# Layer 0 attention of a four-layer kernel: storing the q and k parts once and copying them on the load

## The chip, the cores and the metric

The kernel runs on one core of a Trainium2 chip. The metric is the device time of one launch in microseconds (us), lower is better. Of the kernel before there are three timed runs: 2794.5, 2803.77 and 2810.71 us, median 2803.77. The profiled execution is the one of 2810.71 us; its trace spans 2809.4 us.

## The reference

The model has four layers, each an attention and a feed-forward block on `x` (16 batches of 128 x 256). The change is in the attention of layer 0 alone. There, for each of the 16 batches, 128 channels and 256 positions are split into 16 query heads of 8 channels and 4 key heads of 8 channels; each key head serves four query heads:

```python
x = x + tanh(g_xattn[0]) * L0_xattn(layernorm(x), ctx_2048, Wq, bq, Wk, bk, Wv, bv, Wo, bo)
# inside, per batch: q, k with bias and rotary embedding; scores = q.k / sqrt(8);
# softmax over 256 keys; weighted sum of v; output projection with Wo, bo
...
```

The other three layers and the feed-forward blocks follow in order; the next one needs the finished `x`.

## The kernel before

TensorE multiplies in bf16 here, so each float32 value of q and k is written as the sum of three bf16 parts, called hi, mid and lo. A float32-like product takes the six products hi·hi, hi·mid, hi·lo, mid·hi, mid·mid and lo·hi. They are made in one matmul by stacking: rows 64 to 111 of a q stack hold six blocks of 8 rows (q parts hi, hi, hi, mid, mid, lo), and the same rows of a k stack hold k parts in an order in which every pair of blocks is one of the six products. `TERMS = ((0, 3, 0), (1, 2, 3), (2, 1, 5))` says: part 0 three times from block 0, part 1 twice from block 3, part 2 once at block 5.

The parts are computed with (channel, head) on the partitions, 128 rows for q and 32 for k. The stack needs 8 channel rows per block with (head, position) along the row, 4096 columns for q and 1024 for k. That turn is made by a trip through DRAM: `sp_store_queries` and `sp_store_keys` (L819 to L827, through `sp_store_part` at L813) write the parts to `l0_q_parts` and `l0_k_parts`, and `sp_load_stacks` (L829 to L835) reads them back. The store already writes every copy, so in DRAM there are 48 whole rows, and each load is one DMA of 48 rows: 8192 B a row for q (384 KB), 2048 B for k (96 KB).

All of these DMAs are issued by SP's sequencer, in program order, on one queue. For batch b + 3 (loop at L845) it stores q in three DMAs as hi, mid and lo become ready, then k in three, waits until the stack buffer is free (`shifted`, L831), waits for the landing of the stores (L832, L834) and loads. There are three stack buffers in rotation.

TensorE's order is written out in `pe_program`. One batch is 8 steps u, each with two score groups (`pe_scores`, L342, 16 groups per batch), one group of scores again with the row maximum added (`pe_shifted_scores`, L364), and pieces of the batch before (`pe_weigh` L379, turns, projection) and of the batch three ahead (`pe_queries`, `pe_keys`). The scores run 24 groups ahead of the shifted ones (`AHEAD`), so the first score group of batch n, which waits for both stacks of batch n (L334, L335), stands in the middle of batch n - 2, at its fifth step. VectorE reduces each score group to its row maxima (`dve_max`, L532), two banks in turn; ScalarE takes the exponentials (L679). In the same step VectorE also splits the maxima (L540 to L546), normalises (L555, L560) and rotates the next queries (L503 to L506) before it comes to the maxima of that step.

Of the kernel before, what the change touches and what calls it, by code (L numbers as in the profile page):

```python
# [8 lines left out]
BF16 = mybir.dt.bfloat16  # L9
# [6 lines left out]
P = 128  # L16
NB = 16
# [14 lines left out]
TERMS = ((0, 3, 0), (1, 2, 3), (2, 1, 5))  # L32

H0, G0, HD0, T0 = 16, 4, 8, 256
# [14 lines left out]
EPS_RMS = 1e-6  # L49

COLS = 52800
A_AT, B_AT, WORK_AT = 8800, 22900, 34300


# [42 lines left out]
class Machine:  # L97


    def __init__(self, nc, A, out):  # L100
        self.nc, self.A, self.out = nc, A, out
        self.sbuf = nc.alloc_sbuf_tensor("sbuf", [P, COLS], F32).ap()
        self.psum = nc.alloc_psum_tensor("psum", [P, 8 * BANK], F32).ap()
# [86 lines left out]
class L0AttentionWeights:  # L190


    def __init__(self, m):
        self.m = m
        mem = self.mem = Arena(m.sbuf, B_AT, COLS)
        self.wo, self.bo = mem.f32(P), mem.f32(2)
# [27 lines left out]
def l0_attention(m):  # L224
    nc, A = m.nc, m.A
    pe, dve, act, pool, sp = nc.tensor, nc.vector, nc.scalar, nc.gpsimd, nc.sync
# [8 lines left out]
    qpart, kpart = ([early.bf16(3 * T0, rows).rearrange("p (i t) -> p i t", i=3) for _ in range(2)] for rows in (P, 32))  # L235
# [12 lines left out]
    k_stack = [a.bitcast(BF16) for a in k_raw]  # L248
# [3 lines left out]
    q_stack = [a.bitcast(BF16) for a in q_raw]  # L252
    if mem.at > COLS - 5508:
        raise RuntimeError("the stacks reach into the early columns")
    q_dram = m.dram("l0_q_parts", [NB, 48, H0 * T0], BF16)
    k_dram = m.dram("l0_k_parts", [NB, 48, G0 * T0], BF16)
    ffn = l0_ffn(m, Arena(m.sbuf, COLS - 5508, COLS), Arena(m.sbuf, q_at, q_at + 2200), Arena(m.sbuf, q_at + 2200, mem.at))

    q_out = [m.mark(f"tile_stored_{i}") for i in (0, 1)]
    k_out = [m.mark(f"tile_stored_{i}") for i in (2, 3)]  # L260
    q_in = [m.mark(f"rows_loaded_{i}") for i in (0, 1, 2)]
    k_in = [m.mark(f"rows_loaded_{i}") for i in (3, 4, 5)]
# [7 lines left out]
    q_hi, q_rest, q_mid, q_lo = (m.mark(f"q_{s}") for s in ("hi", "rest", "mid", "lo"))  # L270
    k_hi, k_rest, k_mid, k_lo = (m.mark(f"k_{s}") for s in ("hi", "rest", "mid", "lo"))
# [7 lines left out]
    STACK = 64  # L279
# [51 lines left out]
    def pe_scores(v):  # L331
        b, hp, c = v // 16, v // 2 % 8, v % 2
        if v % 16 == 0:
            pe.wait_ge(*q_in[b % 3].at(16 * (b // 3 + 1)))  # L334
            pe.wait_ge(*k_in[b % 3].at(16 * (b // 3 + 1)))  # L335
        if v >= 2:
            pe.wait_ge(*maxed.at(v - 1))
        q3 = q_stack[b % 3].rearrange("p (h t) -> p h t", h=H0)
        k3 = k_stack[b % 3].rearrange("p (g t) -> p g t", g=G0)
        for j in range(2):  # L340
            h = 2 * hp + j
            last = pe.matmul(score_bank[v % 2][:, j * T0:(j + 1) * T0], q3[0:STACK + 48, h, c * P:(c + 1) * P], k3[0:STACK + 48, h // 4, :], start=True, stop=True)  # L342
        last.then_inc(*scored.up())
# [301 lines left out]
    def act_queries_hi(b):  # L645
        act.wait_ge(*q_roped.at(b + 1))
        if b >= 2:
            act.wait_ge(*q_out[b % 2].at(48 * (b // 2)))
        act.activation(qpart[b % 2][:, 0], rope_room(b)[0], ACT.Copy).then_inc(*q_hi.up())

    def act_queries_mid(b):
# [3 lines left out]
    def act_keys_hi(b):  # L655
        act.wait_ge(*k_roped.at(b + 1))
        if b >= 2:
            act.wait_ge(*k_out[b % 2].at(48 * (b // 2)))
        act.activation(kpart[b % 2][:, 0], rope_room(b)[2][0:32], ACT.Copy).then_inc(*k_hi.up())

    def act_keys_mid(b):
# [148 lines left out]
        sp.wait_ge(*v_made.at(b - 2))  # L810
        sp.dma_start(ctx_t[b % 3], A["ctx_2048"][b]).then_inc(*ctx_in[b % 3].up(16))

    def sp_store_part(b, dram, part, blocks, heads, done):  # L813

        dst = dram[b].rearrange("(c d) (h t) -> c d h t", c=6, h=heads)[blocks].rearrange("n d h t -> (d h) n t")
        n = dst.shape[1]
        sp.dma_start(dst, part.unsqueeze(1).broadcast_to([part.shape[0], n, T0])).then_inc(*done.up(16))

    def sp_store_queries(b):  # L819
        for i, made, blocks in ((0, q_hi, slice(0, 3)), (1, q_mid, slice(3, 5)), (2, q_lo, slice(5, 6))):  # L820
            sp.wait_ge(*made.at(b + 1))
            sp_store_part(b, q_dram, qpart[b % 2][:, i], blocks, H0, q_out[b % 2])

    def sp_store_keys(b):
        for i, made, blocks in ((0, k_hi, slice(1, 6, 2)), (1, k_mid, slice(0, 5, 4)), (2, k_lo, slice(2, 3))):
            sp.wait_ge(*made.at(b + 1))
            sp_store_part(b, k_dram, kpart[b % 2][:, i], blocks, G0, k_out[b % 2])  # L827

    def sp_load_stacks(b):  # L829
        if b >= 3:  # L830
            sp.wait_ge(*shifted.at(8 * (b - 3) + 8))  # L831
        sp.wait_ge(*q_out[b % 2].at(48 * (b // 2 + 1)))  # L832
        sp.dma_start(q_stack[b % 3][STACK:STACK + 48], q_dram[b]).then_inc(*q_in[b % 3].up(16))
        sp.wait_ge(*k_out[b % 2].at(48 * (b // 2 + 1)))  # L834
        sp.dma_start(k_stack[b % 3][STACK:STACK + 48], k_dram[b]).then_inc(*k_in[b % 3].up(16))  # L835

    def sp_program():
        for b in range(3):
# [414 lines left out]
def l1_attention(m):  # L1253
    nc, A = m.nc, m.A
    pe, dve, act, pool, sp = nc.tensor, nc.vector, nc.scalar, nc.gpsimd, nc.sync
    w = m.l1_weights
    mem, low = Arena(m.sbuf, WORK_AT, COLS), Arena(m.sbuf, A_AT, B_AT)
    N = N2
# [2345 lines left out]
```

## Time and profile before

| | us |
|---|---|
| median of three runs | 2803.77 |
| lowest, highest run | 2794.5, 2810.71 |
| profiled execution | 2810.71 |
| its span | 2809.4 |
| attention of layer 0, from the start | about 289 |
| one batch in it, undisturbed | 18.0 |

A row of the timeline gives start, length, engine, source line, operation and what is written and read. "SPq" and "ACTq" are the issuing of a DMA by a sequencer, not the transfer. A window row gives for each engine the busy time and the count of instructions, then the granted clock of TensorE as a share of full speed, the mean busy share of the 16 DMA engines, and GB/s. Lines such as L342 are those of the kernel before. The traces write `l_q_parts` for `l0_q_parts` and its namesakes in later layers.

### The profile page before, as it was taken

What the parts mean: (1) busy time and instruction counts of PE and PEld (TensorE: products, weight loads), DVE (VectorE), ACT (ScalarE), POOL (GpSimd) and SP (SyncE); (2) the same over time, 40 slices, a digit from 0 to 9 for tenths busy, and PEclk for the clock granted to TensorE, in tenths of its full rate; (3) what the DMA queues carried; (4) which work ended last, traced back from release to release, by engine and by line L of the source; (5) the groups of instructions that cost most, each with busy time, mean ns of one, the idle gap of its engine ahead of it and who ended that gap; (6) DMA issues with size and microseconds to landing.
All of it is one profiled execution on the core that took longest, in us unless ns stands there. A gap on an engine that the chain in (4) does not pass through costs nothing.

```text
span 2809.4 us, 35322 instructions
## 1 busy us (share of the span) xinstructions
PE 2102.0 (75%) x12566; PEld 1381.9 (49%) x12566; DVE 1718.0 (61%) x3770; ACT 948.3 (34%) x2148; POOL 561.5 (20%) x627
## 2 busy tenths in 40 slices
PE   6888899999467777777668555554699999973853
PEld 3444365555255666655533333332466676651421
DVE  8888545443478777777742677775356666652344
ACT  3666411111144444544411233331244344431310
POOL 2222000000212111111010222210113333322164
PEclk8999999999678888888879677776899999986965
DMA  4532110000212122221010243111000000008568
GB/s 113 131 87 61 37 44 1 0 1 0 51 37 49 34 48 53 53 47 38 18 59 3 77 103 82 53 29 65 1 1 23 23 15 3 1 1 237 182 103 87
DMA packets 150669, 143.99 MB, mean 51 GB/s; under 512 B 82760, under 2 KB 129360, under 8 KB 146560
## 3 DMA queue, kind: packets, MB, share of 16 engines
q1 hardware_dynamic: 133504, 120.07, 17.1%
q0 software_dynamic: 9216, 16.82, 4.1%
q10 hardware_dynamic: 7776, 4.86, 0.5%
q8 instruction: 101, 1.65, 0.2%
q14 instruction: 72, 0.59, 0.1%
HBM read 102.86 MB, written 46.79 MB: 53 GB/s over the span
## 4 chain that ended last, share of the span: by engine, by line
PE 54%; DVE 30%; issue 5%; ACT 5%; DMA 3%; SPq 2%; POOL 1%; ACTq 0%; DVEq 0%
PE psum L981 8%; PE psum L1001 4%; PE psum L2769 4%; PE psum L1407 4%; PE psum L2695 3%; DVE sbuf L1516 2%; DVE sbuf L1514 2%; DVE sbuf L1512 2%; PE psum L379 2%; PE psum L1805 2%; DVE sbuf L532 2%; PE psum L2762 2%; PE psum L1381 2%; PE psum L1398 2%; PE psum L2744 2%
## 5 line engine op out<-in xcount | busy, mean ns | idle before, releaser
L1381 PE MATMUL psum<-sbuf 128*128 128x128 f32 x1024 | 157.4, 304 | 125.8 <-ACT sbuf L1626 77.8
L981 PE MATMUL psum<-sbuf 128*128 128x512 f32 (+1 forms) x544 | 246.7, 597 | 0.0
L1633 ACT ACTIVATE sbuf<-psum 128x1024 f32<-128x1024 f32 x128 | 131.0, 1023 | 320.0 <-PE psum L1381 320.0
L179 POOL TENSOR_TENSOR sbuf<-sbuf 128x1 f32<-128x1 f32 x128 | 74.0, 581 | 777.5 <-DVE sbuf L171 776.9
L1381 PEld LDWEIGHTS psum<-sbuf 128*128 128x128 f32 x1024 | 126.2, 156 | 141.8 <-ACT sbuf L1626 88.4
L532 DVE TENSOR_REDUCE sbuf<-psum 128x2 f32<-128x512 f32 x256 | 164.7, 684 | 32.0 <-PE psum L342 31.0
L3081 ACT ACTIVATE sbuf<-psum,sbuf 128x128 f32<-128x128 f32 x256 | 113.7, 454 | 188.4 <-DVE sbuf L2917 188.4
L1107 DVE SCALAR_TENSOR_TENSOR sbuf<-sbuf,psum 128x512 f32<-128x512 f32 (+1 forms) x68 | 46.8, 688 | 193.7 <-ACT sbuf L1170 193.7
L981 PEld LDWEIGHTS psum<-sbuf 128*128 128x128 f32 (+1 forms) x544 | 100.6, 188 | 106.4 <-issue 104.0
L1170 ACT ACTIVATE sbuf<-psum 128x512 f32<-128x512 f32 (+1 forms) x68 | 40.6, 597 | 310.1 <-PE psum L981 310.1
L679 ACT ACTIVATE sbuf<-psum 128x1024 f32<-128x1024 f32 x128 | 130.6, 1022 | 42.2 <-PE psum L364 35.3
L1626 ACT ACTIVATE sbuf<-psum,sbuf 128x128 f32<-128x128 f32 x512 | 138.7, 386 | 16.6 <-DVE sbuf L1522 16.6
L1522 DVE TENSOR_REDUCE sbuf<-psum 128x8 f32<-128x1024 f32 x64 | 78.1, 1220 | 95.2 <-PE psum L1373 95.1
L1681 POOL TENSOR_TENSOR sbuf<-sbuf 128x256 f32<-128x256 f32 x64 | 46.5, 727 | 428.8 <-DVE sbuf L1532 428.8
L1407 PE MATMUL psum<-sbuf 128*128 128x256 f32 x256 | 102.3, 586 | 36.8 <-DVE sbuf L1528 33.6
L1001 PE MATMUL psum<-sbuf 128*128 128x256 f32 (+1 forms) x544 | 129.2, 380 | 0.7 <-DVE sbuf L1112 0.7
L2695 PE MATMUL psum<-sbuf 128*128 128x256 f32 x512 | 121.9, 394 | 3.4 <-DVE sbuf L2875 1.9
L1512 DVE TENSOR_TENSOR sbuf<-psum,sbuf 128x1024 f32<-128x1024 f32 x64 | 77.9, 1217 | 74.3 <-PE psum L1373 73.6
L2769 PE MATMUL psum<-sbuf 128*128 128x256 f32 x512 | 121.5, 387 | 1.8 <-DVE sbuf L2931 1.8
L342 PE MATMUL psum<-sbuf 112*128 112x256 bf16 x512 | 104.9, 290 | 22.7 <-DVE sbuf L532 17.5
L3448 POOL DMA_INDIRECT sbuf<-l_slot_outputs,sbuf x96 | 92.3, 961 | 145.3 <-DMA l_slot_outputs<-sbuf 100.0
L1001 PEld LDWEIGHTS psum<-sbuf 128*128 128x128 f32 (+1 forms) x544 | 102.7, 190 | 37.5 <-issue 24.0
(368 smaller groups left out, 4700.9 us busy)
## 6 DMA issues: line engine op xcount, KB each, us to landing
sbuf<-in_l_gu_pairs SPq DMA_DIRECT2D x32, 384.0 KB, 7.6
sbuf<-l_q_parts SPq DMA_DIRECT2D x16, 384.0 KB
l_q_parts<-sbuf SPq DMA_DIRECT2D x64, 96.0 KB, 2.0
l_k_parts<-sbuf SPq DMA_DIRECT2D x64, 96.0 KB, 2.0
sbuf<-l_q_parts SPq DMA_DIRECT2D x32, 192.0 KB
sbuf<-l_k_parts SPq DMA_DIRECT2D x32, 192.0 KB
sbuf<-in_l_down_pairs SPq DMA_DIRECT2D x32, 192.0 KB, 8.4
sbuf<-l_q_parts SPq DMA_DIRECT2D x32, 128.0 KB
```

What stands on the lines that cost most here:

```text
L532: dve.tensor_reduce(top3[:, 2 * hp:2 * hp + 2, c], score_bank[v % 2].rearrange("p (j t) -> p j t", j=2), AXX, ALU.max, negate=True).then_i ...
L679: act.activation(e_t[u % 12], shift_bank[u % 2], ACT.Exp).then_inc(*exped.up())
L981: last = pe.matmul(up_bank[v % 2][0:M, n * BANK:(n + 1) * BANK], wn[:, k, fs], xt_t[blk % 2][:, k, :], start=(k == 0), stop=(k == KD - 1))
L1001: last = pe.matmul(acc[:, i * D:(i + 1) * D], h_t[v % 3][0:M, i * P:(i + 1) * P], w.proj[0:M, f, :], start=(f == 0 and i % 2 == 0), stop=( ...
L1381: last = pe.transpose(turn_bank[:, j * P:(j + 1) * P], d_t[u % 4][:, j * P:(j + 1) * P], m.ident)
L1407: last = pe.matmul(av_bank[:, 0:D], attn_t[0][:, j * P:(j + 1) * P], w.wo[:, j, :], start=(j == 0), stop=(j == 7))
L1512: dve.tensor_tensor(d3, s3, mask_t[b % 2].unsqueeze(1).broadcast_to([P, 8, S]), ALU.add).then_inc(*mask_used.up())
L1626: last = act.activation(d_t[u % 4][:, j * P:(j + 1) * P], score_bank[u % 2][:, j * P:(j + 1) * P], ACT.Identity, bias=max_t[u % 4][:, j:j ...
L1633: act.activation(e_t[u % 4], turn_bank, ACT.Exp).then_inc(*exped.up())
L2695: last = pe.matmul(q_bank[:, j * N:(j + 1) * N], w.wq[:, k, (4 * g + j) * P:(4 * g + j + 1) * P], xt_t[pair % 2][:, k, :], start=(k == 0), ...
L2769: last = pe.matmul(out_bank[:, 0:D], o_t[b % 2][:, h * P:(h + 1) * P], w.wo[:, h, :], start=(h == 0), stop=(h == H3 - 1))
L3081: last = act.activation(e_t[u % 3][:, j * P:(j + 1) * P], score_bank[:, j * P:(j + 1) * P], ACT.Exp, bias=mt[:, j:j + 1], scale=rq[:, lo + ...
```

## The change

Each part is now stored once, in one DMA for q (128 rows x 3 parts x 256 positions) and one for k, after the last of the three parts is ready. The DRAM tensors are laid out as part, row, position, each row of 256 positions followed by 32 unused elements (`PAD`), so a row is 512 B at a pitch of 576 B. The copying moves to the load: three DMAs for q, one for each entry of `TERMS` (24, 16 and 8 stack rows), in which the source is read three times, twice and once, and three for k, which read parts 0 to n - 1. The order of the k blocks changes to 0, 1, 2, 0, 1, 0; with q's 0, 0, 0, 1, 1, 2 they give the same six products. The counts that others wait for change with the number of DMAs: 16 for the stores instead of 48, and 48 for the loads instead of 16.

```diff
+PAD = 32
...
-    q_dram = m.dram("l0_q_parts", [NB, 48, H0 * T0], BF16)
-    k_dram = m.dram("l0_k_parts", [NB, 48, G0 * T0], BF16)
+    q_dram = m.dram("l0_q_parts", [NB, 3, P, T0 + PAD], BF16)[:, :, :, 0:T0]
+    k_dram = m.dram("l0_k_parts", [NB, 3, 32, T0 + PAD], BF16)[:, :, :, 0:T0]
...
-            pe.wait_ge(*q_in[b % 3].at(16 * (b // 3 + 1)))
-            pe.wait_ge(*k_in[b % 3].at(16 * (b // 3 + 1)))
+            pe.wait_ge(*q_in[b % 3].at(48 * (b // 3 + 1)))
+            pe.wait_ge(*k_in[b % 3].at(48 * (b // 3 + 1)))
...
     def sp_store_queries(b):
-        for i, made, blocks in ((0, q_hi, slice(0, 3)), (1, q_mid, slice(3, 5)), (2, q_lo, slice(5, 6))):
-            sp.wait_ge(*made.at(b + 1))
-            sp_store_part(b, q_dram, qpart[b % 2][:, i], blocks, H0, q_out[b % 2])
+        sp.wait_ge(*q_lo.at(b + 1))
+        sp.dma_start(q_dram[b].rearrange("i r t -> r i t"), qpart[b % 2]).then_inc(*q_out[b % 2].up(16))
...
     def sp_load_stacks(b):
         if b >= 3:
             sp.wait_ge(*shifted.at(8 * (b - 3) + 8))
-        sp.wait_ge(*q_out[b % 2].at(48 * (b // 2 + 1)))
-        sp.dma_start(q_stack[b % 3][STACK:STACK + 48], q_dram[b]).then_inc(*q_in[b % 3].up(16))
-        sp.wait_ge(*k_out[b % 2].at(48 * (b // 2 + 1)))
-        sp.dma_start(k_stack[b % 3][STACK:STACK + 48], k_dram[b]).then_inc(*k_in[b % 3].up(16))
+        sp.wait_ge(*q_out[b % 2].at(16 * (b // 2 + 1)))
+        for part, n, at in TERMS:
+            dst = q_stack[b % 3][STACK + HD0 * at:STACK + HD0 * (at + n)].rearrange("p (h t) -> p h t", h=H0)
+            sp.dma_start(dst, q_dram[b, part].rearrange("(d h) t -> d h t", d=HD0).unsqueeze(0).broadcast_to([n, HD0, H0, T0])).then_inc(*q_in[b % 3].up(16))
+        sp.wait_ge(*k_out[b % 2].at(16 * (b // 2 + 1)))
+        for part, n, at in TERMS:
+            dst = k_stack[b % 3][STACK + HD0 * at:STACK + HD0 * (at + n)].rearrange("p (h t) -> p h t", h=G0)
+            sp.dma_start(dst, k_dram[b, 0:n].rearrange("i (d h) t -> i d h t", d=HD0)).then_inc(*k_in[b % 3].up(16))
```

On SP's queue, the DMAs of one batch before the change, with what each waits for (`tile_stored` is the landing of the stores, `diff_turned` the stack buffer coming free):

```order
L817 DMA l_q_parts<-sbuf 128x3x256 [waits q_hi]
L817 DMA l_q_parts<-sbuf 128x2x256 [waits q_mid]
L817 DMA l_q_parts<-sbuf 128x256 [waits q_lo]
L817 DMA l_k_parts<-sbuf 32x3x256 [waits k_hi]
L817 DMA l_k_parts<-sbuf 32x2x256 [waits k_mid]
L817 DMA l_k_parts<-sbuf 32x256 [waits k_lo]
L833 DMA sbuf<-l_q_parts 48x4096 [waits tile_stored_1,diff_turned]
L835 DMA sbuf<-l_k_parts 48x1024 [waits tile_stored_3]
```

The same batch on the same queue after the change (line numbers have moved; L828 is the q load, L832 the k load):

```order
L816 DMA l_q_parts<-sbuf 128x3x256 [waits q_lo]
L820 DMA l_k_parts<-sbuf 32x3x256 [waits k_lo]
L828 DMA sbuf<-l_q_parts 24x16x256 [waits tile_stored_1,diff_turned]
L828 DMA sbuf<-l_q_parts 16x16x256
L828 DMA sbuf<-l_q_parts 8x16x256
L832 DMA sbuf<-l_k_parts 24x4x256 [waits tile_stored_3]
L832 DMA sbuf<-l_k_parts 16x4x256
L832 DMA sbuf<-l_k_parts 8x4x256
```

Eight DMAs remain eight, but four stores have become four loads, and what was 48 rows moved whole is now pieces of 256 elements. No instruction of the other engines moves.

## Rows read from the trace of the kernel before

**Rows 1.** The page: the span.
```profile
span 2809.4 us, 35322 instructions
```

**Rows 2.** Timeline of SP's queue: the q load of four batches.
```profile
152.47 0.37 SPq L833 DMA_DIRECT2D sbuf<-l_q_parts  x1
...
171.17 0.37 SPq L833 DMA_DIRECT2D sbuf<-l_q_parts  x1
...
189.14 0.37 SPq L833 DMA_DIRECT2D sbuf<-l_q_parts  x1
...
207.12 0.36 SPq L833 DMA_DIRECT2D sbuf<-l_q_parts  x1
```

**Rows 3.** Who waited for whom, engines, to 650 us: us, times, longest.
```profile
PE psum L342 <- DMA sbuf<-l_k_parts: 4.4, 1, 4.4
```

**Rows 4.** The same for SP's own queue.
```profile
SPq L835 <- DMA l_k_parts<-sbuf: 9.5, 15, 1.3
```

**Rows 5.** Windows of 0.5 us after the load at 189.14.
```profile
193.50:194.00 0.50, 0.50 (x6) 0.36 (x5) 0.50 (x1) 0.37 (x2) 0.00 (x0) 1.00 0.15 31
```

**Rows 6.** Timeline, 194.9 to 196 us: first score group of batch 10.
```profile
195.17 0.38 PE L342 MATMUL psum<-sbuf 112*128 112x256 bf16 x2
```

**Rows 7.** Chain of waits, 150 to 200 us: start, length, what.
```profile
196.20 0.39 DVE sbuf L503
...
197.45 0.61 DVE sbuf L532
```

**Rows 8.** Chain of waits, first 46 us.
```profile
19.77 1.39 DMA l_k_parts<-sbuf
21.17 3.89 DMA sbuf<-l_k_parts
...
25.20 0.60 PE psum L342 x2
```

**Rows 9.** Timeline of SP's queue in layer 1: loads in three DMAs.
```profile
825.35 1.86 SPq L1739 DMA_DIRECT2D sbuf<-l_q_parts  x3
827.32 1.10 SPq L1739 DMA_DIRECT2D sbuf<-l_k_parts  x3
842.25 0.37 SPq L1715 DMA_DIRECT2D sbuf<-in_mask  x1
```

**Rows 10.** DMA from 833 to 838 us: packets, share of 16 engines.
```profile
DMA packets 46, 0.27 MB, mean 54 GB/s; under 512 B 13, under 2 KB 13, under 8 KB 13
...
q1 hardware_dynamic: 46, 0.27, 14.5%
```

**Rows 11.** DMA from 183 to 184 us, stores of 512 B packets.
```profile
DMA packets 388, 0.19 MB, mean 191 GB/s; under 512 B 16, under 2 KB 388, under 8 KB 388
...
q1 hardware_dynamic: 388, 0.19, 64.5%
```

**Rows 12.** DMA issues to 700 us: size, us from issue to landing.
```profile
l_q_parts<-sbuf SPq DMA_DIRECT2D x16, 192.0 KB, 2.1
```

**Rows 13.** Line 833: duration in ns, first and last start in us.
```profile
L833 SPq DMA_DIRECT2D sbuf<-l_q_parts x16: 313/366/374, 20.2 to 279.1; - x16
```

**Rows 14.** Timeline, first 46 us: maxima of batch 0.
```profile
25.82 11.07 DVE L532 TENSOR_REDUCE sbuf<-psum 128x2 f32<-128x512 f32 x16 [3.20 <-PE psum L342]
```

**Rows 15.** Timeline, 283.4 to 288 us: first scores of batch 15, their maxima.
```profile
284.29 0.38 PE L342 MATMUL psum<-sbuf 112*128 112x256 bf16 x2
...
286.01 2.52 DVE L532 TENSOR_REDUCE sbuf<-psum 128x2 f32<-128x512 f32 x4
```

**Rows 16.** Windows: the same piece of two batches, clock in the sixth value.
```profile
161.00:166.00 5.00, 4.88 (x19) 2.45 (x20) 3.71 (x8) 2.36 (x5) 1.34 (x2) 0.66 0.25 71
179.00:184.00 5.00, 4.11 (x24) 2.40 (x24) 4.42 (x9) 2.72 (x7) 1.08 (x2) 1.00 0.16 44
```

**Rows 17.** DMA from 23.5 to 24.5 us, loads and stores mixed.
```profile
DMA packets 308, 0.19 MB, mean 187 GB/s; under 512 B 18, under 2 KB 287, under 8 KB 307
...
q1 hardware_dynamic: 307, 0.18, 108.2%
```

More of the change, by code:

```diff
@@ L647, in act_queries_hi @@
         if b >= 2:
-            act.wait_ge(*q_out[b % 2].at(48 * (b // 2)))
+            act.wait_ge(*q_out[b % 2].at(16 * (b // 2)))
         act.activation(qpart[b % 2][:, 0], rope_room(b)[0], ACT.Copy).then_inc(*q_hi.up())
@@ L657, in act_keys_hi @@
         if b >= 2:
-            act.wait_ge(*k_out[b % 2].at(48 * (b // 2)))
+            act.wait_ge(*k_out[b % 2].at(16 * (b // 2)))
         act.activation(kpart[b % 2][:, 0], rope_room(b)[2][0:32], ACT.Copy).then_inc(*k_hi.up())
@@ L811, in sp_load_context @@
         sp.dma_start(ctx_t[b % 3], A["ctx_2048"][b]).then_inc(*ctx_in[b % 3].up(16))
[L813 to L817, printed above, removed]
     def sp_store_queries(b):
-        for i, made, blocks in ((0, q_hi, slice(0, 3)), (1, q_mid, slice(3, 5)), (2, q_lo, slice(5, 6))):
-            sp.wait_ge(*made.at(b + 1))
-            sp_store_part(b, q_dram, qpart[b % 2][:, i], blocks, H0, q_out[b % 2])
+        sp.wait_ge(*q_lo.at(b + 1))
+        sp.dma_start(q_dram[b].rearrange("i r t -> r i t"), qpart[b % 2]).then_inc(*q_out[b % 2].up(16))
     def sp_store_keys(b):
-        for i, made, blocks in ((0, k_hi, slice(1, 6, 2)), (1, k_mid, slice(0, 5, 4)), (2, k_lo, slice(2, 3))):
-            sp.wait_ge(*made.at(b + 1))
-            sp_store_part(b, k_dram, kpart[b % 2][:, i], blocks, G0, k_out[b % 2])
+        sp.wait_ge(*k_lo.at(b + 1))
+        sp.dma_start(k_dram[b].rearrange("i r t -> r i t"), kpart[b % 2]).then_inc(*k_out[b % 2].up(16))
     def sp_load_stacks(b):
```

## The prediction, made before the result was known

> **What bounds the kernel now.** I read the page first, then the windows of layer 0, the chain of waits, the waits by line, the timeline of SP's queue, and last the DMA view of short stretches. The span is 2809.4 us [rows 1], and the change touches only the first 289 us of it. There the batches follow each other at an even beat: SP issues the q load of one batch at 189.14 and of the next at 207.12, so a batch takes 17.98 us [rows 2]. TensorE and VectorE hand each other score banks all that time, and the transfers are nowhere in the chain. Only one wait of TensorE for a stack is found, 4.4 us long, at the very start [rows 3]: there the chain runs through the landing of the k store and then the k load, which lands at 21.17 + 3.89 = 25.06, and the first scores start at 25.20 [rows 8].
>
> That the loads do not show does not mean they have room. After the q load issued at 189.14 the DMA engines are still moving 31 GB/s in the half microsecond from 193.5 to 194 [rows 5], and the first score group of that batch (batch 10) starts at 195.17 [rows 6]. From issue to need there are 195.17 - 189.14 = 6.03 us, of which the transfer already takes nearly 5. SP cannot issue earlier: the last k part is computed only just before. This is the place on which the change turns.
>
> **What goes.** Per batch the stores shrink from 960 packets of 512 B to 480. Nobody waits long for them. SP's wait before the k load was 9.5 us over 15 batches [rows 4], it hides in the transfer of the q load, and it stays, since the k store must still land before its load. Storing hi only once lo is ready delays q's store, but it is ready several microseconds before the k parts, which are the later ones. I take nothing for this on either side; it could gain at most the 1.39 us of the k store's landing [rows 8], once.
>
> **What comes: the loads.** The bytes are the same (384 and 96 KB) but in packets of 512 B. From 183 to 184 us only such packets move: 388 of them, few empty, hold 64.5% of 16 engines for 1 us, so 0.645 x 16 / 388 = 0.0266 us each [rows 11]. A store of 192 KB, 384 packets or 24 for each engine, lands 2.1 us after its issue [rows 12]; less 24 x 0.0266 = 0.64 that leaves 1.46 us of fixed head and tail.
>
> What decides is over how many engines a load is spread. The q loads now have the form of layer 1's loads: three DMAs, the source taken three times, twice and once. Layer 1 issues its q loads from 825.35 and its k loads from 827.32 to 828.42, and then nothing until 842.25 [rows 9]. If those rows of 8 KB were shared out evenly (96 rows, 6 an engine), they would be gone by 831. But from 833 to 838 there are still 46 packets, 33 of them of 8 KB, and they hold 14.5% of 16 engines, that is 2.3 engines [rows 10], at up to 0.35 us a packet. So two or three engines carry a long remainder alone. That fits work that is cut along its outermost dimension, the copies: three engines for the load with three copies, two for that with two, and for the last, without copies, the 8 channel rows. And they share engines: one load's 8 rows on an engine are 2.8 us at 0.35, while the remainder lasts ten after the last issue. I take this for the new loads. The first carries 384 packets on three engines, 128 each; the second 256 on two, 128 each; the third 128 on eight, 16 each; the k loads, 192 packets without copies, some 16. The most loaded engine takes 128 + 128 + 16 + 16 = 288 packets, where an even spread would give it 960 / 16 = 60.
>
> The Trainium skill ("DMA: Bandwidth & Descriptors", why a DMA increments its semaphore by 16 and not by 1) states that a DMA uses the largest number of engines up to 16 that divides the slowest dimension of both source and destination, and the lowest-numbered ones. That would be 3 for 3 copies against 24 rows and 2 for 2 against 16, stacked on the same engines, and it speaks against this change. The trace agrees with it as far as the 2.3 busy engines go [rows 10].
>
> So a load now lands 1.46 + 288 x 0.0266 = 9.12 us after its issue, with 6.03 us to go.
>
> **What the delay costs.** Not the whole 3.1 us. When the scores start at 195.17, VectorE still has other work (its splits, normalising and the rotation at 196.20) and comes to their maxima at 197.45 [rows 7], so 197.45 - 195.17 - 0.38 = 1.90 us are covered. I count from one such point to the next. It was 17.98 us. From 197.45 to the next q load's issue at 207.12 [rows 2] are 9.67 us, set by the ropes, parts and k store that follow; then 9.12 to land, 0.14 to wake (25.06 to 25.20, [rows 8]) and 0.38 for the scores: 19.31 us, or 1.33 more. This holds for batches 3 to 14, 12 times: 16.0 us.
>
> Batch 15 has no queries to rotate before it. Its load goes out at 279.1 [rows 13], its maxima began at 286.01 [rows 15]; now 279.1 + 9.12 + 0.14 + 0.38 = 288.7, 2.7 us later.
>
> At the start the load of batch 0 goes out at 20.2 [rows 13] and lands at 29.3 instead of 25.06: 4.3 us, all on the chain. Loads 1 and 2 queue behind it on the same engines. Load 1 can go out when its store has landed, near 30, and lands near 39.3; the 16 groups of batch 0 take 11.07 us [rows 14], so it is wanted at about 40.6. It is just hidden.
>
> **TensorE's clock.** TensorE now stands idle some 3 us longer in each batch than the 2 us or so before. From 161 to 166 us the granted clock was 0.66, from 179 to 184 it was 1.00 [rows 16] (that is, partly 1.2 and wholly 2.4 GHz); the fall came just after a pause of TensorE, and the batch around it took 171.17 - 152.47 = 18.70 instead of 17.98 us [rows 2], 0.7 more. I take one such fall for each of the 13 stalls, 9 us; the bounds are none and two each, 0 and 19.
>
> **Sum.** 16.0 + 2.7 + 4.3 + 9 = 32 us on the profiled execution of 2810.7, which stands 6.9 above the median of the runs: 2843, and 2836 against the median of 2803.8. Layers after that only start later.
>
> **Rivals.**
> 1. Packets are dearer than 0.0266 us. The row measures stores; now they are reads at a pitch of 576 B. From 23.5 to 24.5 us, loads and stores mixed, a packet held 1.082 x 16 / 307 = 0.056 us [rows 17]. At that price a load takes 8.5 us longer, 14 times: 119 more, 2955. Against it: there all engines were writing the same rows, here two or three do. Layer 1's loads, issued at 825.35 and not done at 838 [rows 9, 10], took 12.7 us with half as much again on the engine; 12.7 here would be 3.6 x 14 = 50 more, 2886. I hold that for the upper end.
> 2. The loads are spread over eight or more engines after all, since in layer 1 a third load of the same kind and other shapes are mixed in. Then the transfer takes 60 to 120 packets, 1.6 to 3.2 us. Six issues take 1.86 + 1.10 us [rows 9], so the last lands about 2.6 + 1.5 to 4.7 us after the first, before 6.03. No stall, and at the start between 0.6 us gained and nothing lost: 2803, not slower.
> 3. The engines are as I say, but the delay fits into the cover: it needs only 1.33 us less, for instance the k packets on other engines and a shorter head. What is left is the start, 3 to 7 us: 2808.
>
> There is a rule that gives another time. The Trainium skill ("DMA: Bandwidth & Descriptors", how a descriptor splits into AXI transactions) says that a read that does not start on 256 B fetches from the boundary below. At a pitch of 576 B three of four rows would, for 19 beats of 32 B instead of 16 on average, at 850 MHz 3.5 ns more a packet by an estimate from that page of the Trainium skill, 1.0 us a load, 14 in all: 2850. No row of this trace shows such a read. As a mechanism it is rival 1 at its small end.
>
> **Chances.** The forecast 0.55, its own range 2822 to 2850 from the clock's bounds and a little of the packets. Rival 1: 0.27, from 2850 up, most of it below 2890. Rival 2: 0.10. Rival 3: 0.05. Something that makes it faster, which I see no mechanism for: 0.03. I put the range at 2808 to 2888: below lie rivals 2 and the last, above the dear end of rival 1. A change of over 0.5% is 14 us, about what a measurement can tell. Slower by that: 0.83; within it: 0.14; faster: 0.03.
>
> **What would show it.** TensorE's waits should list the first score matmul waiting for a stack load 14 times, about 3 to 4 us each, instead of once; the q loads should be issued some 19.3 to 20 us apart; after their issue the DMA engines should show two or three busy for some 7 us; the first scores should start near 29.5. If the waits stay at one and the beat at 18.0, the spread is even and rival 2 holds. If the beat is 21 us or more, the packets cost more. If the beat grows without waits for a load, my whole mechanism is wrong.

## The result, and the profile after

The changed kernel takes 2892.86 us, median of four runs (2877.38 to 2896.45); the kernel before, run beside it, 2807.24 (2794.5 to 2814.64). The ratio is 1.030, 95% interval 1.0245 to 1.0354: 3% slower. The prediction said slower, 2836 with a range to 2888. So the direction came, and the size was 86 us instead of 32. The profiled execution is one of 2911.92 us.

What answers to [rows 1] on the page, with two more of its lines:

```profile
span 2910.6 us, 35322 instructions
...
HBM read 102.86 MB, written 42.86 MB: 50 GB/s over the span
...
PE 50%; DVE 28%; DMA 7%; issue 6%; ACT 4%; SPq 3%; POOL 1%; another core or an unknown queue 0%; ACTq 0%; DVEq 0%
```

The stores do shrink: 42.86 MB are written where the page of before has 46.79. But in the chain of waits DMA now has 7% (before 3%), and its second line by name is the q load, which was not among its costliest lines before. The waits to 650 us name it too (us, times, longest), against the one wait of [rows 3]:

```profile
DVE sbuf L533 <- PE psum L343: 105.0, 74, 8.5
...
PE psum L343 <- DMA sbuf<-l_q_parts: 70.5, 13, 6.1
...
PE psum L343 <- DMA sbuf<-l_k_parts: 10.3, 2, 9.6
```

TensorE's first score matmul (L343, before L342) waits for a stack 5.4 us on average in each batch from 3 to 15. VectorE's maxima (L533, before L532) wait behind it.

One batch, in the timeline of SP and TensorE, to be read beside [rows 2] and [rows 6]:

```profile
237.10 5.75 SPq L828 DMA_DIRECT2D sbuf<-l_q_parts  x3
...
242.90 2.11 SPq L832 DMA_DIRECT2D sbuf<-l_k_parts  x3
...
248.58 0.58 PE L343 MATMUL psum<-sbuf 112*128 112x256 bf16 x2 [5.30 <-DMA sbuf<-l_q_parts]
...
260.91 5.64 SPq L828 DMA_DIRECT2D sbuf<-l_q_parts  x3
```

From issue to first scores there are 248.58 - 237.10 = 11.48 us (before 6.03), and from there to the next issue 260.91 - 248.58 = 12.33 (before 207.12 - 195.17 = 11.95). The two make the beat, 23.8 us instead of 17.98. All comparisons below use these two stretches. The issue itself now holds SP for 5.7 us, where it was 0.37.

The chain of waits through the same batch:

```profile
237.40 0.46 SPq L828
...
237.90 1.17 SPq L828
...
239.11 8.81 DMA sbuf<-l_q_parts
247.92 0.66 issue
248.58 0.58 PE psum L343 x2
```

The q load lands at 247.92, 10.8 us after its issue. The scores start 0.66 us later, and by then the k loads have landed too. While the q load moves, the windows show how few engines carry it (sixth value the clock, seventh the share of 16 engines, last GB/s):

```profile
238.00:238.50 0.50, 0.50 (x6) 0.39 (x5) 0.50 (x2) 0.50 (x2) 0.00 (x0) 1.00 0.00 0
238.50:239.00 0.50, 0.50 (x4) 0.20 (x2) 0.47 (x4) 0.27 (x2) 0.00 (x0) 1.00 0.24 37
239.00:239.50 0.50, 0.50 (x6) 0.16 (x8) 0.50 (x2) 0.50 (x1) 0.00 (x0) 1.00 0.07 5
239.50:240.00 0.50, 0.50 (x12) 0.17 (x8) 0.50 (x1) 0.48 (x1) 0.00 (x0) 1.00 0.19 56
...
247.00:247.50 0.50, 0.00 (x0) 0.00 (x0) 0.00 (x0) 0.00 (x0) 0.00 (x0) 0.50 0.15 36
247.50:248.00 0.50, 0.00 (x0) 0.00 (x0) 0.00 (x0) 0.00 (x0) 0.00 (x0) 0.50 0.12 34
248.00:254.00 6.00, 5.42 (x19) 2.71 (x19) 2.68 (x4) 1.73 (x4) 0.05 (x1) 0.53 0.02 5
```

A share of 0.19 is three of 16 engines, 0.12 is two. After a few packets the steady stream begins at 239.5, 2.4 us after the issue, and ends near 247.9. The price of a packet is in the DMA view from 239.5 to 243, beside [rows 11]:

```profile
DMA packets 392, 0.22 MB, mean 61 GB/s; under 512 B 3, under 2 KB 391, under 8 KB 391
...
q1 hardware_dynamic: 391, 0.20, 20.4%
```

That is 0.204 x 16 x 3.5 / 391 = 0.0292 us. And 248:254 in the windows shows the clock at 0.53, about the lower of its two levels (1.2 GHz), after TensorE had stood still: in every batch, where [rows 16] had it once.

Where the time is: layer 1's first mask load (L1712, before L1715) is issued at 798.7 instead of 714.3 us. These are 84.4 us; the last first scores of layer 0 stand at 368.18 instead of 284.29, 83.9 us. So all of it arises in layer 0's attention, and nothing is given back later. The other 17 us between the two profiled executions come after that and are more than the medians show; the runs of one kernel differ by as much.

| stretch | before | after | more | predicted |
|---|---|---|---|---|
| start to the q load of batch 3 | 62.00 | 70.40 | 8.4 | 4.3 |
| from there to the one of batch 15 (12 batches) | 217.15 | 286.43 | 69.3 | 16.0 + 8.3 for the clock |
| from it to its first scores | 5.14 | 11.35 | 6.2 | 2.7 + 0.7 |
| sum | 284.29 | 368.18 | 83.9 | 32 |

### The profile page after: what moved, and what is told of

Read it like the earlier page. It is cut to its first block, busy times and chain, and to the rows that moved or that the text cites. A ratio compares the mean times of both kernels' runs of the same rounds, so it can differ in the third digit from the quotient of the medians.

```text
span 2910.6 us, 35322 instructions
## 1 busy us (share of the span) xinstructions
PE 2129.6 (73%) x12566; PEld 1391.2 (48%) x12566; DVE 1719.7 (59%) x3770; ACT 950.6 (33%) x2148; POOL 561.6 (19%) x627
## 3 DMA queue, kind: packets, MB, share of 16 engines
HBM read 102.86 MB, written 42.86 MB: 50 GB/s over the span
## 4 chain that ended last, share of the span: by engine, by line
PE 50%; DVE 28%; DMA 7%; issue 6%; ACT 4%; SPq 3%; POOL 1%; another core or an unknown queue 0%; ACTq 0%; DVEq 0%
PE psum L978 8%; DMA sbuf<-l_q_parts 4%; PE psum L998 4%; PE psum L1404 4%; PE psum L2766 3%; PE psum L2692 3%; DVE sbuf L1513 2%; DVE sbuf L1511 2%; DVE sbuf L1509 2%; PE psum L1802 2%; PE psum L1378 2%; PE psum L2759 2%; PE psum L2741 2%; PE psum L1395 2%; SPq L828 1%
## 5 line engine op out<-in xcount | busy, mean ns | idle before, releaser
L978 PE MATMUL psum<-sbuf 128*128 128x512 f32 (+1 forms) x544 | 246.5, 596 | 0.0
L533 DVE TENSOR_REDUCE sbuf<-psum 128x2 f32<-128x512 f32 x256 | 167.0, 685 | 106.1 <-PE psum L343 105.0
L343 PE MATMUL psum<-sbuf 112*128 112x256 bf16 x512 | 115.7, 318 | 90.2 <-DMA sbuf<-l_q_parts 70.5
L978 PEld LDWEIGHTS psum<-sbuf 128*128 128x128 f32 (+1 forms) x544 | 100.3, 188 | 106.6 <-issue 104.1
L343 PEld LDWEIGHTS psum<-sbuf 112*128 112x128 bf16 x512 | 45.3, 108 | 178.7 <-DMA sbuf<-l_q_parts 76.3
```

The lines of the kernel that those rows point to most:

```text
L533: dve.tensor_reduce(top3[:, 2 * hp:2 * hp + 2, c], score_bank[v % 2].rearrange("p (j t) -> p j t", j=2), AXX, ALU.max, negate=True).then_i ...
L978: last = pe.matmul(up_bank[v % 2][0:M, n * BANK:(n + 1) * BANK], wn[:, k, fs], xt_t[blk % 2][:, k, :], start=(k == 0), stop=(k == KD - 1))
```

## The experiments

The means below are over batches 4 to 14 for "issue to first scores" and over the 12 batches from 3 to 15 for the beat. Before: 6.00 and 18.10. After: 11.54 and 23.87. A landing, of which the expectations speak, is the issue to first scores less 0.1 us.

**The pitch of the rows.** Is the read dear because rows start between two multiples of 256 B?

```diff
-PAD = 32
+PAD = 128
```

> The changed kernel with PAD = 128 in place of 32: rows of 512 B at a pitch of 768 B, so each starts on a multiple of 256 B; nothing else differs. Theory A (the most loaded engine's packets set the landing, and a packet costs about 31 ns because three of four reads do not start on 256 B): packets come back to about 27 ns, the load lands about 1.3 us earlier (11.4 to about 10.1 us after its issue), the beat of a batch falls from 23.8 to about 22.5 us and the time by about 18 us, to some 2875. Rival B (small reads cost 31 ns wherever they start): beat 23.8, time near 2893.

Measured: 2891.75 us, issue to first scores 11.60, beat 23.78. The DMA view from 240 to 243 us:

```profile
q1 hardware_dynamic: 332, 0.17, 20.2%
```

0.202 x 16 x 3 / 332 = 0.0292 us, to the digit the price at 576 B, and beat and time are those of rival B. The rule that the prediction weighed, that of the Trainium skill ("DMA: Bandwidth & Descriptors", how a descriptor splits into AXI transactions), costs nothing here that can be seen: a row that starts on a boundary takes as long as one that doesn't.

**Long rows, the same copies.** Without the unused elements each stack row is 8 KB of contiguous source, and the number of packets falls by sixteen, but the copies stay the outermost dimension.

```diff
-PAD = 32
+PAD = 0
```

> The changed kernel with PAD = 0: a row's 16 heads then lie together in DRAM, so the q loads move rows of 8192 B, still in three DMAs with the source taken three times, twice and once. Theory A (engines set by the copies, 3 and 2, stacked on the same ones): the heaviest engine carries 8 + 8 + 1 rows of 8 KB and a few of k, about 17 x 0.31 = 5.3 us plus 0.3, so the load lands about 1.5 + 5.6 = 7 to 7.5 us after its issue, still over the 6.0 it has; the beat is about 20 us, the time about 2840. Rival C (many small packets are the cost, not the few engines): it lands after about 5 us as before, the beat is 18.0 and the time near 2807. Rival D (the 12.7 us that layer 1 shows for its loads is what this form costs): beat near 25, time over 2900.

Measured: 2897.64 us, issue to first scores 11.03 (9.5 to 13.0), beat 23.29. Rival C is out, and theory A and rival D have their numbers on either side of these. One batch, issued at 239.58: a window, the chain of waits, and the DMA view from 246 to 248 us:

```profile
247.00:247.50 0.50, 0.00 (x0) 0.00 (x0) 0.47 (x3) 0.00 (x0) 0.00 (x0) 1.00 0.12 49
```

```profile
241.03 7.88 DMA sbuf<-l_q_parts
```

```profile
DMA packets 18, 0.10 MB, mean 52 GB/s; under 512 B 3, under 2 KB 4, under 8 KB 6
...
q1 hardware_dynamic: 18, 0.10, 12.6%
```

At the end two engines work, each with one 8 KB row at a time, while fourteen stand still. So few engines are enough to make the load late: with a sixteenth of the packets the beat is only 0.6 us shorter. That small packets would do no harm without the copies does not follow; a version below asks that.

I had expected 7 to 7.5 us to the landing. The remainder of the two engines is what I count. From 246 to 248 they take 18 - 6 = 12 rows, six each, for at most 0.126 x 16 x 2 / 12 = 0.34 us a row, and in the trace they are alone from about 245.4 to 248.4, that is 8 or 9 rows each. What is longer lies before it. The rows begin to move 1.5 us after the issue, and the 17 of a heaviest engine take about 7.3 us, 0.43 each and not 0.31; they were slower while more than two engines moved. Why is open.

**The same bytes and rows, but the copied dimension on k.** This is the version above with two lines more: q is read from six different blocks in the order 0, 1, 2, 0, 1, 0, and k, a quarter of the bytes, has the copies.

```diff
-            sp.dma_start(dst, q_dram[b, part].rearrange("(d h) t -> d h t", d=HD0).unsqueeze(0).broadcast_to([n, HD0, H0, T0])).then_inc(*q_in[b % 3].up(16))
+            sp.dma_start(dst, q_dram[b, 0:n].rearrange("i (d h) t -> i d h t", d=HD0)).then_inc(*q_in[b % 3].up(16))
...
-            sp.dma_start(dst, k_dram[b, 0:n].rearrange("i (d h) t -> i d h t", d=HD0)).then_inc(*k_in[b % 3].up(16))
+            sp.dma_start(dst, k_dram[b, part].rearrange("(d h) t -> d h t", d=HD0).unsqueeze(0).broadcast_to([n, HD0, G0, T0])).then_inc(*k_in[b % 3].up(16))
```

> The changed kernel with the two block orders exchanged and PAD = 0: q's blocks are parts 0,1,2,0,1,0, read without a copied dimension as k's were, and k's are 0,0,0,1,1,2, read with the source taken three times, twice and once. The same six products. The small tensor (96 KB) now has the form that uses few engines. Theory A: the heaviest engine carries 4 rows of 8 KB and 17 of 2 KB, about 1.2 + 1.4 us; the stack lands 6 to 7.5 us after the q load's issue, the beat is 18.0 to 19.5 us and the time 2800 to 2835, against 2893. Rival J (one DMA in this shape costs its 2 us of head and its issue whatever it carries): landing still over 9 us, beat over 21.

Measured: 2834.88 us beside 2809.71 for before; issue to first scores 7.46, beat 18.97, as theory A said. In the timeline the issue of the three q loads takes 1.1 us, where it was 1.9 in the version above:

```profile
218.66 1.09 SPq L828 DMA_DIRECT2D sbuf<-l_q_parts  x3
...
226.00 0.38 PE L343 MATMUL psum<-sbuf 112*128 112x256 bf16 x2 [1.20 <-issue]
```

```profile
238.00:238.50 0.50, 0.50 (x6) 0.43 (x5) 0.50 (x2) 0.50 (x2) 0.00 (x0) 1.00 0.64 197
238.50:239.00 0.50, 0.50 (x5) 0.20 (x2) 0.47 (x4) 0.26 (x1) 0.00 (x0) 1.00 1.02 279
```

The windows of the next batch (issue at 237.18) have ten and more engines at once a microsecond after the issue. Stores, bytes, row length and number of DMAs are those of the version above, and the batch is 4.3 us shorter. This pair shows what the copied outermost dimension on the large load costs when rows are long. The q source of this version has an outermost dimension of three, two and one as well, as it is written, but each part follows on the one before without a gap. It is the copies, a dimension with step 0, that leave few engines.

**Three loads instead of one, without copies.** The kernel before, its loads cut into 24, 16 and 8 rows.

```diff
-        sp.dma_start(q_stack[b % 3][STACK:STACK + 48], q_dram[b]).then_inc(*q_in[b % 3].up(16))
+        for part, n, at in TERMS:
+            rows = slice(HD0 * at, HD0 * (at + n))
+            sp.dma_start(q_stack[b % 3][STACK:STACK + 48][rows], q_dram[b, rows]).then_inc(*q_in[b % 3].up(16))
```

> The kernel before (every copy stored, whole rows of 8192 and 2048 B in DRAM) with each of its two loads cut into three DMAs of 24, 16 and 8 rows, as the changed kernel cuts them, but without a copied dimension. Theory A (few engines come from the copied dimension): no engine carries a long remainder, the k load lands 6 to 7 us after the q load's issue (5.0 before, plus 1 to 2 for four more issues), so at most a small stall: beat 18.0 to 18.8 us, time 2800 to 2825. Rival H (cutting a load into 24, 16 and 8 rows is what costs, whatever its source): landing after 9 us or more, beat over 20.5, time over 2840.

Measured: 2805.11 us beside 2809.71, as theory A said. Issue to first scores 6.97, beat 18.43. Cutting in three costs about a microsecond of landing and a third of one in the beat, too little for the time of one run to show.

**One DMA for each copy.** Six q loads of 8 rows, none with a copied dimension.

```diff
-            dst = q_stack[b % 3][STACK + HD0 * at:STACK + HD0 * (at + n)].rearrange("p (h t) -> p h t", h=H0)
-            sp.dma_start(dst, q_dram[b, part]...unsqueeze(0).broadcast_to([n, HD0, H0, T0])).then_inc(*q_in[b % 3].up(16))
+            for c in range(at, at + n):
+                dst = q_stack[b % 3][STACK + HD0 * c:STACK + HD0 * (c + 1)].rearrange("p (h t) -> p h t", h=H0)
+                sp.dma_start(dst, q_dram[b, part].rearrange("(d h) t -> d h t", d=HD0)).then_inc(*q_in[b % 3].up(16))
```

> The changed kernel (512 B rows, pitch 576 B) with one DMA for each copy of q, six of 8 rows, none with a copied dimension, so each is cut over 8 engines. The heaviest engine has 6 x 16 + 16 = 112 packets in place of 288. Theory A: 112 x 0.031 = 3.5 us in place of 8.9, so the load lands 5.4 us earlier unless the issue of six DMAs costs more than before: 6 to 8 us after the issue, beat 18 to 20 us, time 2810 to 2845. Rival E (the sequencer's issuing sets it: 5.6 us for the three q loads in the changed kernel): six DMAs take as long or longer, landing stays above 10 us and the time near 2890.

Measured: 2872.86 us, issue to first scores 9.82, beat 21.89. The DMA view from 246.5 to 251.5 us:

```profile
DMA packets 760, 0.36 MB, mean 73 GB/s; under 512 B 52, under 2 KB 760, under 8 KB 760
...
q1 hardware_dynamic: 760, 0.36, 58.1%
```

Now nine engines are busy, and the rate is 73 GB/s instead of 61. Without the 52 tiny packets the price is 0.581 x 16 x 5 / 708 = 0.066 us: the packet has more than doubled. (The share can exceed what the engines have, 108.2% in [rows 17], so busy engines and prices read from it are upper bounds; the rates are not touched by that.) More engines that write the same 8 rows get little more through.

Neither theory had this: A said a beat of 18 to 20 us, E a landing above 10 us and a time near 2890. And it bounds what the copies are to blame for. With none left, 21.89 - 18.10 = 3.8 of the 5.8 us by which the batch had grown are still there. So packets of 512 B make the load late without any copy. Here they come with three more DMAs; small packets without copies in three loads were not run.

**Fewer packets on the fullest engine.** The load of two copies is cut into two of one copy.

```diff
-        for part, n, at in TERMS:
+        for part, n, at in ((0, 3, 0), (1, 1, 3), (1, 1, 4), (2, 1, 5)):
```

> The changed kernel with the q load of two copies cut into two loads of one copy each (8 rows, 64 KB), so four q loads a batch: one with three copies, three without. In the changed kernel a load lands 11.0 to 12.0 us after its issue and the batches are 23.8 us apart. Theory A (what counts is the engine with the most packets, at 0.027 to 0.029 us each): its 288 packets become 128 + 3 x 16 + 16 = 192, 96 fewer, so the loads land 2.6 to 2.8 us earlier, 8.3 to 9.2 us after the issue; beat 21 to 21.6; a time near 2875 less the clock, 2855 to 2880. Theory J (the issue of copied 512 B packets by the sequencer, 5.7 us a batch, sets the landing, whatever the engines): the issue stays 5 us or more and the landing 10.5 or later; beat 23 or more. Theory B8 (writing 8 rows at a time limits, seen in the version of six loads): each 64 KB load takes 0.9 us wherever its packets are, landing 9.3 to 10.5 us, beat 21.5 to 22.7.

Measured: 2894.96 us, issue to first scores 11.56 (10.2 to 13.2), beat 23.64. By the count of packets it should have been 2.7 us less, and it was not. Theory B8 missed too. Theory J had the landing and the beat, but not for its reason: the issue of the q loads took 3.4 us and not 5 or more. The timeline, and the DMA view from 246.5 to 249.5 us:

```profile
242.05 3.41 SPq L828 DMA_DIRECT2D sbuf<-l_q_parts  x4
```

```profile
DMA packets 433, 0.21 MB, mean 70 GB/s; under 512 B 37, under 2 KB 432, under 8 KB 432
...
q1 hardware_dynamic: 432, 0.20, 42.9%
```

0.429 x 16 x 3 / (432 - 37) = 0.052 us for a packet of 512 B, 6.9 engines busy. A third fewer packets on the fullest engine, and each dearer by 78%. So "packets of the fullest engine times a price" holds only with the price measured in the same pattern.

**Is the head made by the first load?** The same three q loads, the one without copies first.

```diff
-        for part, n, at in TERMS:
+        for part, n, at in ((2, 1, 5), (0, 3, 0), (1, 2, 3)):
```

> The changed kernel with its three q loads in another order: the one without copies first, then three copies, then two. Packets for each engine are the same 288. Now the first q packet moves 2.3 us after the issue, where in the kernel before it was 0.86 us. Theory K (the long head belongs to a load of 128 packets for each of few engines, which is prepared before its first packet moves): the first load has only 16 packets for each of 8 engines, so first packets come 1.5 us or less after the issue, its 64 KB move while the copied load is prepared, and the landing is 10.3 to 11.0 us, 0.5 to 1 us earlier; beat 23.0 to 23.5. Theory A alone (only the count of packets and a head of any first load): first packets after 2.3 us as now, landing 11.0 to 12.0, beat 23.8.

Measured: 2868.43 us in one run, but issue to first scores 11.06 and beat 23.68, 0.5 and 0.2 us less than after. Windows from 236 us, issue at 235.30:

```profile
236.00:236.50 0.50, 0.50 (x7) 0.47 (x6) 0.50 (x2) 0.50 (x1) 0.00 (x0) 1.00 0.01 2
236.50:237.00 0.50, 0.50 (x5) 0.24 (x4) 0.47 (x4) 0.42 (x2) 0.00 (x0) 1.00 0.27 78
```

Packets flow 1.2 us after the issue; in the changed kernel the first few moved after 1.4 and the steady stream after 2.4. But by 237.25 only 128 packets have moved, as many as the load without copies has, and the next start at 237.6, again 2.3 us after the first issue. So the small load gains a microsecond and the copied ones gain nothing. Half a microsecond comes through to the landing, the weakest end of what theory K said, and the beat lies outside its 23.0 to 23.5. The timeline shows another thing:

```profile
235.30 2.80 SPq L828 DMA_DIRECT2D sbuf<-l_q_parts  x3
238.14 4.86 SPq L832 DMA_DIRECT2D sbuf<-l_k_parts  x3
```

The q loads are issued in 2.8 us instead of 5.7, and the k loads in 4.9 instead of 2.1. In the changed kernel 3.5 us of the issue lie in the third load, here 3.7 in the first k load. In both the hold falls on the DMA that comes behind the two copied loads. What it waits for was not isolated. The 24 us by which this version's single time lies below after's median are not explained by a beat 0.2 us shorter and are not read as an effect.

**TensorE's clock.** In the pause TensorE is kept busy with 22 matmuls on a constant whose result the scores then overwrite; the wait for the bank's maxima moves ahead of them.

```diff
+        if v % 16 == 0 and b >= 3:
+            for _ in range(22):
+                pe.matmul(score_bank[v % 2][:, 0:BANK], m.ident_bf, m.ident_bf.unsqueeze(1).broadcast_to([P, 4, P]), start=True, stop=True)
```

> The changed kernel with 22 extra bf16 matmuls of 512 columns (about 0.21 us each, 4.7 us) on TensorE ahead of the wait for the stacks of batches 3 to 15; they write a score bank that the real scores overwrite. They fill the pause and leave all else. Theory F (the pause lowers the granted clock to 0.5 for some 5 us after it, and this ate the cover that VectorE's other work gives): the clock stays at 1.00, from the first scores to the next load's issue pass about 10 to 11 us in place of 12.3, the beat is about 21.6 to 22.5 us, the time some 20 to 28 us lower, 2865 to 2873. Rival G (the clock is not what costs; TensorE's order is): beat 23.8, time near 2893 or above.

Measured: 2874.41 us, issue to first scores 11.62 as after, beat 22.76. The windows, beside 248:254 of after, and the chain of the same batch:

```profile
243.00:249.00 6.00, 4.32 (x25) 2.17 (x25) 4.94 (x9) 2.82 (x6) 0.67 (x1) 1.00 0.03 5
```

```profile
243.12 0.38 PE psum L346 x2
...
245.18 0.51 ACTq L676
245.69 0.03 issue
245.72 0.61 ACTq L676
...
247.68 0.90 ACT sbuf L683
...
249.02 0.70 PE psum L402 x2
...
250.41 0.64 DVE sbuf L536
```

The clock stays at 1.00 (2.4 GHz), and from first scores to the next issue there are 11.14 us on average, against 12.33. The fall costs 1.2 us a batch, a little less than theory F said. The chain shows also why the delay is hardly covered: after the pause it runs not through VectorE's stored work but through ScalarE, which issues three transfers of half a microsecond (L676) and takes the exponentials (L683) before TensorE can go on.

**The order of SP's queue, kernel before.** The q load goes ahead of the k stores.

```diff
+            sp_load_q_stack(b + 3)
             sp_store_keys(b + 3)
-            sp_load_stacks(b + 3)
+            sp_load_k_stack(b + 3)
```

> The kernel before, with its one q load issued ahead of the three k stores. Theory A: the q load has 1 us more room and the k store waits behind 3 rows of 8 KB on each engine (about 1 us), so k lands at most 1 us later than before, still within the 6.03 us that there are: beat 18.0, time within 0.5% of before. Theory I (whatever stands behind the q loads on the queue is late by their whole length): q takes some 4 to 5 us, k store and k load after that, k lands 8 to 9 us after the q issue, the beat is 19 to 20.5 and the time 2825 to 2850.

Measured: 2806.09 us beside 2806.13, ratio 0.9991 (0.9952 to 1.003), beat 18.11. The timeline of SP and TensorE:

```profile
185.90 0.32 SPq L833 DMA_DIRECT2D sbuf<-l_q_parts  x1
...
191.05 0.31 SPq L837 DMA_DIRECT2D sbuf<-l_k_parts  x1
...
195.18 0.38 PE L342 MATMUL psum<-sbuf 112*128 112x256 bf16 x2
```

The q load gets 9.3 us instead of 6.03, the k load goes out at 191.05 instead of 190.12, and the scores start at the same moment, 195.18 and 195.17. Theory A holds: the loads have at least that much room before the change. The prediction's "SP cannot issue earlier" is true of the k load only; the q load went out 3.2 us earlier.

**The same order in the changed kernel.**

> The changed kernel with the three q loads issued ahead of the k store instead of behind it; they need only q's store and a free stack buffer, and both are there about 3.3 us earlier. Theory A (the engine that carries the q loads sets the landing): the stack is complete up to 3 us earlier, the beat falls from 23.8 to about 20.5 to 21.5 us, the time by 30 to 45 us, to 2850 to 2865. Rival I (the k loads and their wait for the k store set it): the k store and k loads now queue behind the q loads on the same engines and in the sequencer, nothing is gained, beat 23.8 or more.

Measured: 2891.24 us, beat 23.75. Timeline:

```profile
242.72 5.83 SPq L828 DMA_DIRECT2D sbuf<-l_q_parts  x3
...
248.59 1.21 SPq L820 DMA_DIRECT2D l_k_parts<-sbuf  x1
...
253.10 2.11 SPq L834 DMA_DIRECT2D sbuf<-l_k_parts  x3
...
256.77 0.58 PE L343 MATMUL psum<-sbuf 112*128 112x256 bf16 x2 [5.42 <-issue]
```

The q load starts earlier and would be in time for more of it, but the k store is issued only when SP is through with the q loads, waits for their packets, and the k loads go out at 253.10. What q gains, k loses, as rival I said.

**The same order with the copies on k.**

> As the swapped version (q read from six different blocks, copies only on the k load, no unused elements between rows), with the three q loads issued ahead of the k store instead of behind it. In the swapped version a load landed 6.5 to 7.9 us after its issue, the beat was 18.3 to 19 us, and the time 2834.9, of which the first scores are late by some 2.5 us. Theory A (what is left of the loss is the landing of the q load, which starts only after the k store was issued): the q loads start about 1 us earlier, land about 1 us earlier, the beat is 18.0 to 18.5, and the time 2810 to 2828. Theory I (the k store then queues behind 384 KB of q loads, as in the changed kernel with its q loads first, where k landed 14 us after the q issue): the k load lands 9 to 10 us after the q issue, later than now, the beat is 19 to 21 and the time 2840 to 2870.

Measured: 2816.95 us beside 2806.13, ratio 1.0044 (1.0004 to 1.0083), issue to first scores 9.85, beat 18.74. The time is where theory A put it and the beat above its 18.0 to 18.5; the k load landed 9 to 10.6 us after the q issue, as theory I said, whose beat and time did not come. It is the best of the versions that store once, and still 0.4% behind the kernel before.

## Why the prediction was right in direction and wrong in size

**The mechanism held in part.** The loads with a copied outermost dimension run on three, then two engines and land after the scores want them. The seventh value of the windows shows it, and so does the pair of versions that differ only in where the copies are. The rule of the Trainium skill ("DMA: Bandwidth & Descriptors", why a DMA increments its semaphore by 16 and not by 1) agrees with this trace as to the three and two engines.

What did not hold is "What decides is over how many engines a load is spread". With 112 packets on the fullest engine instead of 288 the first scores still came 9.82 us after the issue, and with 192 they came after 11.56, no sooner than without that cut. Few engines and small packets are each enough: without the copies the beat was 21.89, with long rows 23.29, and only with long rows and no copies on q 18.97, against 23.87 with both.

**The landing, 9.12 us predicted.** The step that failed is "1.46 + 288 x 0.0266 = 9.12". In its place there are 2.4 us until the stream runs, about 288 x 0.0292 = 8.4 us of packets, and 0.66 for the k loads and the wake: 11.48, against 9.26 with the wake of 0.14. The fixed part is short by 1.5 us and the packets by 0.7. That is 2.3 us in 12 batches, 28 of the 52 us missed. (Of the 388 packets of [rows 11] 16 were under 512 B; without them the price there is 0.645 x 16 / 372 = 0.0277.) The fixed part had been taken from a store on all 16 engines [rows 12], and nothing in it speaks for a load on three. I had not foreseen the issue of 5.7 us either, with layer 1's 1.86 us for 8 KB rows before me [rows 9]. It is not what sets the landing by itself: with an issue of 1.9 and of 3.4 us the first scores came after 11.03 and 11.56.

**The room, read wrongly.** I took the 31 GB/s of [rows 5] for the stack still moving. The DMA view of the kernel before, from 193.5 to 194 us:

```profile
DMA packets 21, 0.02 MB, mean 31 GB/s; under 512 B 6, under 2 KB 21, under 8 KB 21
```

Rows of the q and k loads have 8 and 2 KB, and here is nothing of 2 KB or more: it is the context load behind them (L811). The last k packet started at 193.11, so there were some 1.9 us to spare and not one. The sum did not use this.

**The cover, 1.90 us predicted.** It was right that VectorE has other work then [rows 7], wrong that it is the last to be late. With the clock held, first scores to next issue fell from 12.09 on average to 11.14, 0.95 us of cover. ScalarE's transfers and exponentials come next, and I had named nobody who would be late after VectorE. Another 11 us.

**The clock, 0.7 us a fall predicted.** One fall in each batch, as said, but 1.2 us each. The fall of [rows 16], from which I took the price, was shorter: 0.66 over 5 us is 3.4 us at the lower level. Here 0.50 from 247 to 248 and 0.53 from 248 to 254 make 6.6 us or more. Another 6 us.

**The start and batch 15.** The first scores stand at 30.98 instead of 25.20, 5.8 us late and not 4.3, though the load went out at 19.48, 0.7 us sooner than before. Load 1 was to be "just hidden", and nearly was: TensorE waited 0.65 us for it. But the timeline of TensorE has a wait there that I had not looked for:

```profile
42.58 0.59 PE L343 MATMUL psum<-sbuf 112*128 112x256 bf16 x2 [0.65 <-DMA sbuf<-l_k_parts]
...
51.42 1.04 PE L365 MATMUL psum<-sbuf 128*128 128x512 bf16 x2 [2.28 <-DMA sbuf<-sbuf]
```

The shifted scores (L365) wait 2.28 us (before 0.6) for ScalarE's small transfer of the maxima, while load 2, issued at 42.8, is on the way. The two moved at the same time; that the one held the other up was not tested. So the q load of batch 3 went out at 70.40, 8.4 us late instead of 4.3. Batch 15 lost 6.2 instead of 3.4 with its clock. Together 7 us.

The three terms leaned the same way: each was a single figure from one row, and none was a bound. In all 32 + 28 + 11 + 6 + 7 = 84 us.

**The rivals.** Rival 1, dearer packets, came nearest in time (2886 at "12.7 us", layer 1's span of loads), and its reason was wrong by half: the packet costs 0.0292, not 0.056, but the landing as a whole was near the one that layer 1 showed. That it came so near is in part luck, as the 12.7 us belong to rows of 8 KB and half as many again. Layer 1's transfers were still the nearest row in kind, and the forecast should have gone by them. Rivals 2 and 3 are out: 0.12 to 0.2 of the engines, and a wait in every batch. Nor would rival 2's even spread have saved these loads at 512 B a packet, as the version with one DMA for each copy shows. The sign that I gave for dear packets, "a beat of 21 us or more", would have misled, as a long head makes the same beat.

**The stores** were taken at nothing, and in the steady batches no wait for one is left, not even the one before the k load that was to stay: SP is still issuing the q loads then. At the start SP waits twice for q's store, 5.4 us in all and 2.9 before; whether that is part of what the start lost was not separated.

## What to carry to other kernels

When copies move from a store to a load, look at which dimension is outermost on the side that is then waited for: a copy count of 3 or 2 there leaves the transfer to three or two engines. If the copies can't go, put them on the smallest tensor; here that took 4.3 us out of a batch. It did so with rows of 8 KB: look at the length of the rows as well, since packets of 512 B without any copies left a batch 3.8 us too long. And price a new transfer by the slowest row of its own kind, from issue to landing, not by a fixed part of one kind and a packet of another; then ask who is late after the engine that gives the cover.

## What the runs showed of the hardware that was not expected

- The sequencer took 5.7 us to issue three loads of together 768 packets of 512 B with copies, 1.9 us with rows of 8 KB and copies, and 1.1 us without copies. Before it, a load of 48 rows took 0.37. Of the 5.7 us 3.5 fell on the load behind the two copied ones; with the load without copies in front, 3.7 fell on the first k load.
- The steady stream of a copied load began 2.4 us after the issue; a load without copies in front had its packets moving after 1.2 us, and did not bring the copied ones forward.
- Loads of 8 rows without copies kept nine engines busy at 0.066 us a packet of 512 B and brought 73 GB/s; three engines with 0.0292 us brought 61. What limits it was not isolated.
- A pitch of 576 B or 768 B gives the same 0.0292 us a packet.
